# A PSUM bank of their own for the convolution scores, three banks instead of four for the products, and new orders of all engines, in a fused two-part graph network

### What is the reference?

```python
# x: (32, 256, 384), adj: (32, 256, 256); l = 0, 1 in each part
# attention layers (kernel layers 0 and 1)
m_left, m_right = h @ W_left[l].T, h @ W_right[l].T
u_left, u_right = h @ m_left^T / sqrt(384), h @ m_right^T / sqrt(384)
u = u_left * triu(adj) + u_right * swapaxes(triu(adj, 1))
e = exp(u) * adj
ctx = (e / (sum(e) + 1e-10)) @ (h @ W_lin[l].T + b_lin[l])
h = relu((ctx - mean) / (std(ddof=1) + 1e-3) * ln_a[l] + ln_b[l])
# x = layernorm(x + h)
# convolution layers (kernel layers 2 and 3)
a = softmax(h @ h^T / sqrt(384)) * adj
attn = a / (sum(a) + 1e-10)
hl, hs, hr = h @ Wl[l].T + bl[l], h @ Ws[l].T + bs[l], h @ Wr[l].T + br[l]
ctx = (attn * upper) @ hl + diag(attn) * hs + (attn * lower) @ hr
h = relu(layernorm(ctx) * ln_w[l] + ln_b[l])
# out = layernorm(x + h)
```

### What does the change do?

The convolution scores get a bank of their own, `score_ps`, with semaphores `scored` and `score_free`; the turn buffer holds turns alone; the products go round three banks instead of four. The wait for the bias rows is made on one semaphore per transfer. The orders of all four engines are written anew.

```diff
 LAYERS = 4
 VW = D + 2
 SCALE = 1.0 / float(D) ** 0.5
-GEMM_BANKS = 4
+GEMM_BANKS = 3
 BANK = 512
 
 PROJECT, VALUE, SCORE = "project", "value", "score"
...
 
 PROGRAMS = {
     "pe": """
-        turn/2/1- value_self/3/0/0- context/3/0- value_left/3/1/0- value_right/3/1/0- score/3/1-
-        value_self/3/1/0- project/0/0/1 shift/3/1- project/0/0/0 value_self/3/1/1- project/0/0/2 value/0/0/0
-        value_left/3/1/1- score/0/0/0 value_right/3/1/1- score/0/0/1 value/0/0/1 context/3/1- value/0/1/0
-        context/0/0 project/0/1/0 project/0/1/2 project/0/1/1 value/0/1/1 turn/0/0 score/0/1/0 score/0/1/1
-        project/1/0/0 project/1/0/2 context/0/1 project/1/0/1 value/1/0/1 score/1/0/0 turn/0/1 score/1/0/1
-        value/1/0/0 project/1/1/2 context/1/0 project/1/1/1 project/1/1/0 value/1/1/1 score/1/1/0 score/1/1/1
-        turn/1/0 value/1/1/0 score/2/0 context/1/1 value_self/2/0/0 shift/2/0 value_left/2/0/0 value_right/2/0/1
-        value_right/2/0/0 value_left/2/0/1 value_self/2/0/1 turn/1/1 context/2/0 score/2/1 value_self/2/1/0
-        value_left/2/1/1 value_left/2/1/0 shift/2/1 value_self/2/1/1 turn/2/0 value_right/2/1/0
-        value_right/2/1/1 value_left/3/0/0 score/3/0 context/2/1 value_self/3/0/1 value_right/3/0/0 shift/3/0
-        value_right/3/0/1 value_left/3/0/1
+        context/0/0- project/0/1/0- project/0/1/2- project/0/1/1- turn/0/0- value/0/1/1- score/0/1/0-
+        score/0/1/1- project/1/0/2- project/1/0/1- project/1/0/0- context/0/1- score/1/0/0- score/1/0/1-
+        value/1/0/1- value/1/0/0- turn/0/1- context/1/0- project/1/1/0- project/1/1/2- project/1/1/1-
+        value/1/1/1- score/1/1/0- score/1/1/1- turn/1/0- value/1/1/0- score/2/0- context/1/1- value_self/2/0/1-
+        value_right/2/0/0- shift/2/0- value_left/2/0/0- value_left/2/0/1- value_self/2/0/0- value_right/2/0/1-
+        turn/1/1- context/2/0- value_self/2/1/0- score/2/1- value_left/2/1/0- value_left/2/1/1-
+        value_right/2/1/0- shift/2/1- turn/2/0- value_right/2/1/1- value_self/2/1/1- score/3/0- context/2/1-
+        value_left/3/0/0- value_left/3/0/1- value_self/3/0/0- shift/3/0- value_right/3/0/1- value_right/3/0/0-
+        turn/2/1- value_self/3/0/1- context/3/0- value_self/3/1/1- score/3/1- value_self/3/1/0-
+        value_left/3/1/0- project/0/0/0 value/0/0/1 project/0/0/2 shift/3/1- project/0/0/1 value_right/3/1/1-
+        value_left/3/1/1- score/0/0/0 value_right/3/1/0- score/0/0/1 value/0/0/0 context/3/1- value/0/1/0
     """,
     "act": """
-        seed_value_self/2/0/1- value_right/2/0/0- value_left/2/0/1- finish/1/1- probs/2/0- turn/1/1-
-        value_self/2/0/1- seed_value_left/2/1/1- seed_value_self/2/1/1- seed_value_left/2/1/0-
-        seed_value_self/2/1/0- value_self/2/1/0- score/2/1- value_left/2/1/1- norm/2/0- value_left/2/1/0-
...
+        value_left/3/0/1- value_self/3/0/0- attend/3/0- seed_value_right/3/0/0- norm/2/1- seed_value_self/3/0/1-
+        value_right/3/0/0- value_right/3/0/1- probs/3/0- turn/2/1- value_self/3/0/1- seed_value_self/3/1/1-
+        value_self/3/1/1- seed_value_self/3/1/0- seed_value_left/3/1/0- turn/in/0 value_self/3/1/0-
+        seed_value/0/0/1 score/3/1- value_left/3/1/0- project/0/0/0 value/0/0/1 project/0/0/2 attend/3/1-
+        seed_value_right/3/1/1- seed_value_left/3/1/1- project/0/0/1 value_right/3/1/1- value_left/3/1/1-
+        seed_value_right/3/1/0- probs/3/1- finish/3/0- value_right/3/1/0- seed_value/0/0/0 attend/0/0
...
     """,
     "dve": """
-        finish/1/1- value_right/2/0/1- value_right/2/0/0- value_left/2/0/1- probs/2/0- turn/1/1- merge/2/0-
-        score/2/1- value_left/2/1/0- value_left/2/1/1- turn/2/0- mask/2/1- value_right/2/1/0- value_right/2/1/1-
...
+        value_right/3/0/0- value_right/3/0/1- probs/3/0- turn/2/1- merge/3/0- score/3/1- turn/in/0
+        value_left/3/1/0- norm/3/0- project/0/0/0 value/0/0/1 resid/3/0- stats/3/0- project/0/0/2 mask/3/1-
+        project/0/0/1 value_right/3/1/1- value_left/3/1/1- probs/3/1- score/0/0/0 value_right/3/1/0- score/0/0/1
+        attend/0/0 turn/in/1 value/0/0/0 merge/3/1- context/0/0 norm/0/0 value/0/1/0 norm/3/1- project/0/1/0
+        resid/3/1- project/0/1/2 project/0/1/1 turn/0/0 value/0/1/1 score/0/1/0 stats/3/1- score/0/1/1
+        attend/0/1 project/1/0/2 project/1/0/0 project/1/0/1 context/0/1 score/1/0/0 norm/0/1 score/1/0/1
...
     """,
     "pool": """
-        stats/1/1- merge/2/0- merge/2/1- merge/3/0- stats/3/0- mask/2/0 merge/3/1- context/0/0 mask/2/1
-        stats/3/1- context/0/1 context/1/0 stats/1/0 context/1/1
+        stats/1/0- context/1/1- stats/1/1- merge/2/0- merge/2/1- merge/3/0- stats/3/0- merge/3/1- context/0/0
+        mask/2/0 stats/3/1- mask/2/1 context/0/1 context/1/0
     """,
 }
 
...
-TURN_AT = ordinals("pe", (TURN, SCORE), lambda item: item[1] >= (2 if item[0] == SCORE else 0))
+TURN_AT = ordinals("pe", (TURN,), lambda item: item[1] >= 0)
+
+SCORE_AT = ordinals("pe", (SCORE,), lambda item: item[1] >= 2)
 TURN_HI_AT = ordinals("act", (TURN,), lambda item: item[1] == 1)
 PROBS_AT = ordinals("act", (PROBS,))
 CHUNK_AT = ordinals("act", (TURN,), lambda item: item[1] in (0, 2))
...
         gemm_ps = [ps(f"gemm_ps{b}", [P, BANK]) for b in range(GEMM_BANKS)]
+        score_ps = ps("score_ps", [P, BANK])
         turn_ps = ps("turn_ps", [P, 2 * BANK])
         ctx_ps = ps("ctx_ps", [P, ROWS, BANK])
         row_sums = ctx_ps[:, :, D]
...
-        bias_loaded = sem("bias_loaded")
+        bias_loaded = [sem(f"bias_loaded{n}") for n in range(2)]
...
+        scored = sem("scored")
+        score_free = sem("score_free")
...
 
             def score_convolution(i, item):
                 _, l, s, _ = item
-                if TURN_AT[i, item]:
-                    pe.wait_ge(turn_free, TURN_AT[i, item])
-                out = turn_ps[:, 0:BANK]
+                if SCORE_AT[i, item]:
+                    pe.wait_ge(score_free, SCORE_AT[i, item])
+                out = score_ps
                 for r in range(ROWS):
 
                     ahead = ((1, 2), lambda: featured(i, item), lambda k: featured_hi(i, item, k)) if r == 0 else ()
                     last = product(out[:, r * S:(r + 1) * S],
                                    [features(s, k, tile(r)) + features(s, k, slice(0, S)) for k in range(KC)], *ahead,
                                    fresh=(r == 0))
-                last.then_inc(turn_filled, 1)
+                last.then_inc(scored, 1)
 
             def shift_scores(i, item):
 
...
                 pe.wait_ge(shift_ready, i * 4 + nth(item) - 4 + 1)
                 pe.wait_ge(sums_done, i * 4 + nth(item) - 4 + 1)
                 for r in range(ROWS):
-                    last = nc.tensor.matmul(turn_ps[:, r * S:(r + 1) * S], ones[:, :], probsT[s][:, 0, 0:S],
+                    last = nc.tensor.matmul(score_ps[:, r * S:(r + 1) * S], ones[:, :], probsT[s][:, 0, 0:S],
                                             start=False, stop=True, skip_group_check=True)
                 last.then_inc(shifted, 1)
 
...
-                    act.wait_ge(bias_loaded, 16 if item[1] == 0 else 32)
+                    act.wait_ge(bias_loaded[min(item[1], 1)], 16)
...
                     nc.scalar.copy(z[s][:, g, :], bank[:, 0:D]).then_inc(gemm_free[GEMM_AT[i, item] % GEMM_BANKS], 1)
                 elif stage == ATTEND and l >= 2:
                     act.wait_ge(shifted, i * 4 + n - 4 + 1)
-                    nc.scalar.activation(scores[s][:, :, :].rearrange("p r j -> p (r j)"), turn_ps[:, 0:BANK],
-                                         ACT.Exp, scale=SCALE).then_inc(turn_free, 1)
+                    nc.scalar.activation(scores[s][:, :, :].rearrange("p r j -> p (r j)"), score_ps[:, :],
+                                         ACT.Exp, scale=SCALE).then_inc(score_free, 1)
                 elif stage == ATTEND:
                     for r in range(ROWS):
                         released(act, i, (SCORE, l, s, r))
...
 
                     act.wait_ge(max_ready, i * 4 + n - 4 + 1)
                     for r in range(ROWS):
-                        last_exp = nc.scalar.activation(work[s][:, r * S:(r + 1) * S], turn_ps[:, r * S:(r + 1) * S],
+                        last_exp = nc.scalar.activation(work[s][:, r * S:(r + 1) * S], score_ps[:, r * S:(r + 1) * S],
                                                         ACT.Exp, scale=SCALE, bias=col(s, NMAX + r, 1),
                                                         accum_out=col(s, Z + r, 1))
                     last_exp.then_inc(sums_done, 1)
...
             def row_max(i, item):
 
                 _, l, s, _ = item
-                dve.wait_ge(turn_filled, TURN_AT[i, item] + 1)
-                step(vec.tensor_reduce(col(s, MAXV), turn_ps[:, 0:BANK].rearrange("p (r j) -> p r j", r=ROWS),
+                dve.wait_ge(scored, SCORE_AT[i, item] + 1)
+                step(vec.tensor_reduce(col(s, MAXV), score_ps[:, :].rearrange("p (r j) -> p r j", r=ROWS),
```

(37 more changed lines are left out.)

### What does the profiler show before the change?

The page is one execution under the profiler, slowest core; times in us unless marked ns, Lnnn a source line. Parts: engine busy times, 40 slices in busy tenths (PEclk is TensorE's granted clock), DMA queues, the critical chain, the costliest instruction groups (busy, mean ns, idle before and its releaser), DMA issues.

```text
span 2035.9 us, 36195 instructions
## 1 busy us (share of the span) xinstructions
PE 1997.6 (98%) x12996; PEld 1974.5 (97%) x12996; DVE 1528.4 (75%) x4398; ACT 1082.4 (53%) x2373; POOL 204.7 (10%) x425
## 2 busy tenths in 40 slices
PE   7999999999999999999999999999999999999996
PEld 6999999999999999999999999999999999999996
DVE  5867778687777777777677786777867777777776
ACT  4564654646455465555645556455464645546454
POOL 1001010010100101011010100101001010010100
PEclk9999999999999999999999999999999999999999
DMA  5210010101101011010010101001010110101100
GB/s 198 67 44 21 18 60 18 48 24 32 40 17 55 17 32 40 17 55 18 31 40 17 55 24 40 24 17 56 24 47 24 32 40 17 55 17 32 40 1 16
DMA packets 62255, 74.68 MB, mean 37 GB/s; under 512 B 3840, under 2 KB 61824, under 8 KB 61952
## 3 DMA queue, kind: packets, MB, share of 16 engines
q1 hardware_dynamic: 62080, 72.37, 11.1%
HBM read 59.77 MB, written 12.58 MB: 36 GB/s over the span
## 4 chain that ended last, share of the span: by engine, by line
PE 94%; DVE 3%; ACT 1%; DMA 1%; issue 1%; SPq 0%; POOL 0%; ACTq 0%; DVEq 0%; POOLq 0%
PE gemm_ps L391 47%; PE ctx_ps L525 17%; PE gemm_ps L438 12%; PE turn_ps L391 7%; PE gemm_ps L443 6%; PE turn_ps L507 3%; DMA x_mid<-w_dram 1%; DVE hT L750 1%; PE turn_ps L494 1%; ACT hT L628 1%; DVE small L841 0%; DVE w_lo L729 0%; DVE proj L738 0%; DVE arena L903 0%; SPq L339 0%
## 5 line engine op out<-in xcount | busy, mean ns | idle before, releaser
L391 PE MATMUL gemm_ps<-w_hi,hT 128*128 128x384 f32 x3072 | 845.2, 339 | 4.9 <-ACT gemm_ps L605 4.9
L391 PEld LDWEIGHTS gemm_ps<-w_hi,hT 128*128 128x128 f32 x3072 | 562.1, 188 | 7.1 <-ACT gemm_ps L605 6.1
L391 PE MATMUL gemm_ps<-w_lo,hT 128*128 128x384 f32 x1536 | 519.3, 338 | 0.0
L1031 POOL TENSOR_TENSOR small<-small,exps 128x2 f32<-128x2 f32 x192 | 142.2, 741 | 1742.3 <-DVE small L959 723.2
L525 PE MATMUL ctx_ps<-val,probsT 128*128 128x386 f32 x1344 | 311.5, 340 | 0.8 <-DVE probsT L795 0.6
L610 ACT CAST proj<-gemm_ps 128x512 fp32r<-128x512 f32 x192 | 112.7, 587 | 345.1 <-PE gemm_ps L443 345.1
L438 PE MATMUL gemm_ps<-hT,w_hi 128*128 128x256 f32 x1152 | 283.6, 283 | 6.4 <-ACT hT L624 6.4
L391 PEld LDWEIGHTS gemm_ps<-w_lo,hT 128*128 128x128 f32 x1536 | 289.0, 188 | 0.0
L438 PE MATMUL gemm_ps<-hT,w_lo 128*128 128x256 f32 x1152 | 283.3, 282 | 0.0
L605 ACT COPY gemm_ps<-bias_rows 128x384 f32<-128x384 f32 x512 | 240.5, 487 | 18.8 <-DVE val L738 17.8
L525 PEld LDWEIGHTS ctx_ps<-val,probsT 128*128 128x128 f32 x1344 | 239.3, 189 | 3.3 <-DVE probsT L795 1.0
(11 more groups left out here) (95 smaller groups left out, 2684.0 us busy)
## 6 DMA issues: line engine op xcount, KB each, us to landing
x_in<-x_dram SPq DMA_DIRECT2D x32, 384.0 KB, 3.2
out_dram<-arena SPq DMA_DIRECT2D x32, 384.0 KB, 2.4
arena<-xT_dram SPq DMA_DIRECT2D x30, 384.0 KB, 3.2
adj<-adj_dram SPq DMA_DIRECT2D x32, 256.0 KB, 2.7
adjT<-adjT_dram SPq DMA_DIRECT2D x32, 256.0 KB, 3.1
sym<-side_dram SPq DMA_DIRECT2D x32, 256.0 KB, 3.7
x_mid<-w_dram SPq DMA_DIRECT2D x28, 192.0 KB, 2.5
arena<-w_dram SPq DMA_DIRECT2D x8, 192.0 KB, 4.5
```

The lines of the kernel that those rows point to most:

```text
L391: ins = nc.tensor.matmul(out, st, mv, start=(fresh and done == 0), stop=(done == len(first + last) - 1), skip_group_check=not fresh)
L1031: gp.tensor_tensor(dst, src, exponent, ALU.pow).then_inc(pow_done, 1)
```

### What were the times without the change?

| | |
|---|---|
| median of 3 runs | 2038.09 us (2038.08 to 2040.69) |
| profiled execution, its own time | 2037.62 us |
| its span in the trace | 2035.9 us |
| PE busy | 1997.6 us (98%), 12996 instructions |
| PE weight loads busy | 1974.5 us (97%) |
| DVE busy | 1528.4 us (75%) |
| ACT busy | 1082.4 us (53%) |
| POOL busy | 204.7 us (10%) |
| mean granted TensorE clock | 0.997 of full speed |

### Faster or slower?

The kernel needs nearly the same time, 0.18% less.

| | before | changed |
|---|---|---|
| median, 11 runs each | 2038.51 us (2037.56 to 2044.63) | 2035.23 us (2034.11 to 2037.36) |
| ratio to before | | 0.9982, 95% interval 0.9973 to 0.9990 |
| span of the profiled execution | 2035.9 us | 2033.6 us |

A forecast was written before the change was run, and what follows sets the result against it. TensorE was taken to bound the kernel, with about 22 us at most to win by order. New order -8, lost bank +5 and start +1 summed to -2 us, or 2036 us, range 2024 to 2050 us.

The forecast's parts named there:

- The old order already hid the coupling of scores and turn.: Turn buffer: a turn's wait until the scores were exponentiated was already hidden, so moving the scores out removes no visible wait.
- the waits for seeds and for a split projection: Waits that show in the kernel before: 4.9 us for seeds in the whole run, 4.6 us once for a split projection.
- The new order wins 0.5 us per pair, 8 us.: TensorE's weight-load idle: the new order was credited with half a microsecond per pair, 8 us.
- The lost bank costs 0.3 us per pair, 5 us.: Product banks, three instead of four: queueing for a bank was charged 0.3 us per pair, 5 us.
- The slack: Product banks: two other products (2 x 1.6 us) cover a bank's 1.5 us return, leaving about 1.3 us for queueing.
- the strongest opposite case of the prediction: VectorE's long items hold banks, TensorE waits 1 us per pair more, 2054 us; slower had chance 0.28.
- The start loses 3 us in front of the second product and wins perhaps 2 us before the first scores.: Start: second product waits 3 us more for its third weight set's split, perhaps 2 us less before first scores; sum +1.

### Why the prediction came out right, and which of its steps were wrong

The prediction said 2036 us (2024 to 2050), a gain of 2 us, and 2035.23 us was measured, a gain of 3.3 us. With a ratio of 0.9982 the outcome is "within 0.2%", which it had given 0.34, and not the one that it held likeliest (0.38 for faster by over 0.2%). That the time came so close is luck in part: it had the steady part at -3 us (-8 for the orders, +5 for the lost bank), the start at +1 and nothing for the end; in the profiled executions the 15 steady pairs gave -1.25 us, the start +0.77 and the end -1.8.

The main cause of the outcome: the score bank takes away waits for the turn buffer, which the new orders would otherwise have, and the new orders in turn make three product banks enough. Each half alone loses. With the new orders but the scores back in the turn buffer the kernel took 2056.91 us with three product banks and 2055.08 us with four; with the bank change under the old orders (six seeds later on ScalarE) it took 2139.49 us. Together they take 2035.23 us. So little is left of the 20 to 22 us that the score bank is worth under the new orders because the kernel before had arranged itself around its shared buffer: sharing cost it 0.37 us a pair, where it costs the new orders 1.30 us.

- "The old order already hid the coupling of scores and turn." Right one way, wrong the other. No turn of the kernel before waited for scores to be exponentiated. But the first scores of each pair waited for the turn: they started only behind the VectorE subtraction that reads the turn buffer, 0.37 us a pair or 5.8 us in 16 pairs. The page had the row (scores, idle before them 3.2 us, their weight loads 8.4 us), and the prediction named only the waits for seeds and for a split projection. With its own bank the first scores start 0.40 us before that subtraction ends. With the scores put back in the turn buffer the wait returned, at 0.46 us a pair, and the turn that the new orders place right behind the score shift waited another 0.85 us a pair.
- "The new order wins 0.5 us per pair, 8 us." Over-sized as a net term. The waits that went add up to 0.77 us a pair, but 0.56 us came back where two contexts now begin straight behind a turn, before ScalarE has copied the product computed just ahead of it, and 0.1 us in small distances. A pair fell from 124.51 to 124.43 us, 1.25 us over the 15 pairs. With one swap of two products, so that one of the two contexts finds its values copied, the kernel took 2031.17 us: this wait alone held back 4.1 us.
- "The lost bank costs 0.3 us per pair, 5 us." Wrong in the steady part. TensorE waits there once, 0.3 us, for a seed. The fourth bank given back (scores in the turn buffer, new orders) brought 1.8 us in the whole run. The slack was argued per product; what counts is what the order puts between a product and the one three later. Under the old orders, which seed four products ahead, the same loss cost 101 us; the strongest opposite case of the prediction (1 us a pair) was too small for those orders and did not occur for the new ones.
- "The start loses 3 us in front of the second product and wins perhaps 2 us before the first scores." The mechanism was right and both sizes were too small: 3.96 us lost and 4.3 us won (4.81 to 0.49 us extra before the scores). By these two the start would be shorter. The stretch to the middle of the first pair became 0.77 us longer, where 1 us was summed, mostly through waits that the prediction did not have: the next one grew from 2.05 to 2.79 us, and two of 0.5 and 0.9 us for a bank and a seed came up behind it. Splitting the weights sooner gave nothing (2036.34 us): the chunk lands at about 15.6 us, and the wait moves to the scores.
- The end was not in the sum. It gave 1.8 us, more than all 15 pairs. There is no next pair to fill in, two products instead of one now lie between the last scores and their shift, and TensorE's pauses there fell from 4.5 to 3.2 us. With the scores put back in the turn buffer 1.3 us of it were gone, the two waits of a pair.

### What carries over to other kernels?

A split of the buffers and an order belong together: the new allotment alone cost 5% here (by the product bank that it takes away), the order alone 0.8%, and both together gained 0.2%. When TensorE seems full, look at the gaps of its weight loads and at rows that return once a period, since matmul overlap showed a wait of 0.37 us as 0.20 us; the time lost itself is read from the distances between matmul starts. In a hand-written order keep at least one other product between a product and the first reader of its copy; a few short transposes do not cover a 0.48 us copy and its handover.

### What did the runs show of the hardware?

A pause in the start phase can cost more than its length, but it does not each time. In the kernel before TensorE stood idle for 4.6 us before the first scores, and then:

```profile
26.00:30.00 4.00, 3.56 (x12) 3.28 (x13) 3.19 (x7) 2.59 (x6) 0.00 (x0) 0.57 0.27 65
```

The granted clock was 0.57 in the mean of these 4 us, between the two levels of 1.2 and 2.4 GHz, and twelve matmuls went through where the changed kernel, with a pause of 0.33 us there, had 22 at full clock:

```profile
26.00:30.00 4.00, 3.67 (x22) 3.38 (x21) 2.11 (x5) 1.38 (x3) 0.00 (x0) 1.00 0.32 99
```

With the weights split sooner, the 2.85 us pause before the scores was followed by the same fall (0.50 in that window), and the twelve matmuls behind it took 4.21 us. Yet all kernels with the new orders have the same pause of 2.6 us a little later, behind the first scores, and what follows it differs. The changed kernel, then the one with two products swapped (the timeline's row behind the pause, and the window that follows):

```profile
33.83 0.41 PE L394 MATMUL gemm_ps<-w_hi,hT 128*128 128x384 f32 x1 [2.63 <-ACT hT L627]
...
34.00:37.00 3.00, 3.00 (x18) 2.89 (x18) 3.00 (x6) 0.52 (x2) 0.00 (x0) 1.00 0.27 83
```

```profile
34.06 0.66 PE L394 MATMUL gemm_ps<-w_hi,hT 128*128 128x384 f32 x1 [2.63 <-ACT hT L627]
...
34.00:37.00 3.00, 2.94 (x9) 2.97 (x10) 3.00 (x6) 0.74 (x2) 0.00 (x0) 0.51 0.15 30
```

Eighteen matmuls went through in 3 us in one and nine in the other. So the length of a pause alone does not decide, and what does is open here.

The clock column doesn't tell all. Before its pause of 3.67 us at 13.8 us the changed kernel's matmuls of 256 columns start 0.21 us apart, behind it those of 384 columns 0.32 us; from 22.5 us on it is 0.12 and 0.175 us. The window of 16 to 20 us says 1.00 all the same, as do all its windows of the start. The slow pace is no effect of the pause, since it was there before it:

```profile
11.91 0.41 PE L441 MATMUL gemm_ps<-hT,w_hi 128*128 128x256 f32 x1
12.12 0.41 PE L441 MATMUL gemm_ps<-hT,w_lo 128*128 128x256 f32 x1
...
17.97 0.52 PE L394 MATMUL gemm_ps<-w_lo,hT 128*128 128x384 f32 x1
18.29 0.52 PE L394 MATMUL gemm_ps<-w_hi,hT 128*128 128x384 f32 x1
...
22.59 0.28 PE L441 MATMUL gemm_ps<-hT,w_hi 128*128 128x256 f32 x1
22.71 0.28 PE L441 MATMUL gemm_ps<-hT,w_lo 128*128 128x256 f32 x1
```

In the kernel before, whose TensorE had no pause between 10.3 and 21.5 us, the faster pace began at 15.9 us. With the weights split sooner it was there at 16.82 us, right behind a pause of 2.36 us. The start of a program is best timed by the distances of its matmuls.
